# A recommender's embedding gathers from a DRAM copy of the table with 128 copies of its last row

## What was changed

A DRAM scratch `table` of 12500 + 128 rows is filled at the start: four copies of a quarter of `emb` each, put into the queue of weight loads behind k-tile 6, and 128 copies of the last row. An index beyond the table is clamped not to 12499 but to 12500 + its partition. The gathers of tiles 1 to 15 read `table`, those of tile 0 read `emb` and skip the rows out of range, over an `xb` that ScalarE filled with the last row. `progress` is gone, and the gather that put rows under the mixed k-tile's zeros is a plain load. The order of TensorE's pieces in a tile changes a little (pair sums and the next tile's group 0 one or two pieces earlier), and in tiles 0 and 1 so does the order of the weights' rounding and of the small `v` products.

```diff
-V_BEHIND = {3: 3, 6: 4, 9: 5}
+V_BEHIND = {9: 3, 10: 4, 11: 5}
+TABLE_BEHIND = 6
+COPIES = 4
+COPY_ROWS = VOCAB // COPIES
+COPY_RUN = 25
...
+STEADY = (0, "own 1", 1, 2, 3, "factor prev", 4, "own 2", "late prev", 13, 14, "own 3", 15, 16, 17, 18, 5,
+          "gram 0", 6, "gram 1", 7, "gram 2", 8, "gram 3", 9, 10, "next 0", 11, 12)
-STEADY = (0, "own 1", 1, 2, 3, "factor prev", 4, "own 2", "late prev", 13, 14, "own 3", 5, 15, 16, 17, 18, 6, 7,
-          "gram 0", 8, "gram 1", 9, "gram 2", 10, "gram 3", 11, "next 0", 12)
-FIRST = (0, 1, 2, 3, "own 1", 4, 5, 6, "v 4", "own 2", 7, 8, "v 5", "own 3", 9, 10, "gram 0", "gram 1", 11,
+FIRST = (0, 1, 2, 3, "own 1", 4, 5, 6, "own 2", "v 3", 7, 8, "v 4", "own 3", "v 5", 9, 10, "gram 0", "gram 1", 11,
          "gram 2", "gram 3", "next 0", 12)
...
-            (PART_PAD + even, left - even, row + even)]
+            (PART_PAD + even, left - even, row + even), (PART, PART_PAD - PART, PAIR_ROW0)]
...
-    return np.zeros((P, FK), np.int32)
+    return np.arange(VOCAB, VOCAB + P, dtype=np.int32).reshape(P, FK)
...
+    table = nc.dram_tensor("table_scratch", (VOCAB + P, DIM), F32, kind="Internal").ap()
...
-        idx = sb("idx", [P, 2, CATE], U32)
+        idx = idx_all[:, 0:2 * CATE].rearrange("p (x f) -> p x f", x=2)
...
+            sp.dma_start(last_row[:, :], emb[VOCAB - 1:VOCAB, :].to_broadcast([P, DIM])).then_inc(last_row_in, 16)
...
+            def table_copy(n):
+
+                part = slice(n * COPY_ROWS, (n + 1) * COPY_ROWS)
+                runs = [t[part, :].rearrange("(a r) d -> a (r d)", r=COPY_RUN) for t in (table, emb)]
+                return runs[0], runs[1], table_in[n]
...
+                if k == TABLE_BEHIND:
+                    loads += [table_copy(n) for n in range(COPIES)]
...
+                if n == 2 * IN_FLIGHT:
+                    sp.wait_ge(last_row_in, 16)
+                    sp.dma_start(table[VOCAB:VOCAB + P, :], last_row[:, :]).then_inc(last_rows_in, 16)
...
-            def rows_under_zeros():
-
-                nc.gpsimd.indirect_dma_start(
-                    out=raw_lo[EK + FT][PART:PART_PAD, :], out_offset=None, in_=W1,
-                    in_offset=bass.IndirectOffsetOnAxis(ap=rows_sb[0:PART_PAD - PART, 0:1], axis=0),
-                ).then_inc(w1_pad, 16)
-
-            def progress(x, f):
-
-                if f == 7:
-                    pool.wait_ge(f_trans, x - 1)
-                    stands_alone(pool)
-                elif f == 10:
-                    pool.wait_ge(l_trans, x - 1)
-                    stands_alone(pool)
-                elif f == 14:
-                    pool.wait_ge(trans_ready, NG * x)
-                    stands_alone(pool)
-                elif f in (21, 23, 25):
-                    pool.wait_ge(gram_ready, FILLS * (x - 1) + (f - 19) // 2)
-                    stands_alone(pool)
...
-                    if not first:
+                    if first:
+                        pool.wait_ge(filled, g + 1)
+                    else:
                         pool.wait_ge(trans_ready, NG * (x - 1) + g + 1)
                         stands_alone(pool)
                     for f in range(2 * a, 2 * b):
-                        if tied:
-                            progress(x, f)
...
+                        if first:
+                            done = nc.gpsimd.indirect_dma_start(out=to, out_offset=None, in_=emb, in_offset=at_row,
+                                                                bounds_check=VOCAB - 1, oob_is_err=False)
+                        else:
+                            done = nc.gpsimd.indirect_dma_start(out=to, out_offset=None, in_=table, in_offset=at_row)
+                        done.then_inc(gathered[g], 16)
 
             gather(0, 0, first=True)
+            for n in range(COPIES):
+                pool.wait_ge(table_in[n], 16)
+            pool.wait_ge(last_rows_in, 16)
             gather(1, 1)
-            pool.wait_ge(rows_in, 16)
-            rows_under_zeros()
...
+            def fill(g):
+
+                a, b = GROUPS[g]
+                to = xb[:, 2 * a * DIM:2 * b * DIM].rearrange("p (f d) -> p f d", d=DIM)
+                nc.scalar.copy(to, last_row[:, :].unsqueeze(1).to_broadcast([P, 2 * (b - a), DIM])).then_inc(filled, 1)
...
-                TS(to.bitcast(I32), f, 0.0, float(VOCAB - 1), ALU.max, ALU.min).then_inc(count, 1)
...
+                TS(to.bitcast(I32), f, 0.0, most, ALU.max, ALU.min).then_inc(count, 1)
+
+            index_chain(0, 0, CATE, idx[:, 0, :], float(VOCAB), idx_done)
+            dve.wait_ge(rows_in, 16)
+            nc.vector.tensor_copy(limit[:, :], rows_sb[:, :]).then_inc(idx_step, 1)
+            index_chain(4, CATE, TILES * CATE, idx_all[:, CATE:TILES * CATE], limit[:, 0:1])
```

More of the change, by code:

```diff
@@ L81 @@
 V_FIRST = (V_TILES - 1, 0, 1, 2)
-V_BEHIND = {3: 3, 6: 4, 9: 5}
+V_BEHIND = {9: 3, 10: 4, 11: 5}
+TABLE_BEHIND = 6
 V_LAST = 5
 IN_FLIGHT = 4
+COPIES = 4
+COPY_ROWS = VOCAB // COPIES
+COPY_RUN = 25
 STEADY = (0, "own 1", 1, 2, 3, "factor prev", 4, "own 2", "late prev", 13, 14, "own 3", 15, 16, 17, 18, 5,
           "gram 0", 6, "gram 1", 7, "gram 2", 8, "gram 3", 9, 10, "next 0", 11, 12)
[L89 to L92, removed]
-STEADY = (0, "own 1", 1, 2, 3, "factor prev", 4, "own 2", "late prev", 13, 14, "own 3", 5, 15, 16, 17, 18, 6, 7,
-          "gram 0", 8, "gram 1", 9, "gram 2", 10, "gram 3", 11, "next 0", 12)
-FIRST = (0, 1, 2, 3, "own 1", 4, 5, 6, "v 4", "own 2", 7, 8, "v 5", "own 3", 9, 10, "gram 0", "gram 1", 11,
+FIRST = (0, 1, 2, 3, "own 1", 4, 5, 6, "own 2", "v 3", 7, 8, "v 4", "own 3", "v 5", 9, 10, "gram 0", "gram 1", 11,
          "gram 2", "gram 3", "next 0", 12)
 SECOND = (0, 1, 2, 3, "factor prev", "own 1", "late prev", 13, 4, 14, 5, 15, 6, "own 2", 16, 17, 18, 7, "own 3", 8, 9,
-          "gram 0", 10, "gram 1", "gram 2", "gram 3", 11, "next 0", 12)
+          "gram 0", "gram 1", 10, "gram 2", "gram 3", 11, "next 0", 12)
 LAST = (0, "own 1", 1, 2, 3, "factor prev", 4, "own 2", "late prev", 13, 14, 15, "own 3", 16, 17, 18, 5,
@@ L183, in build @@
         idx_all = sb("idx_all", [P, TILES * CATE], U32)
-        idx = sb("idx", [P, 2, CATE], U32)
-        rows_sb = sb("rows_sb", [P, FK], U32)
+        idx = idx_all[:, 0:2 * CATE].rearrange("p (x f) -> p x f", x=2)
+        rows_sb = sb("rows_sb", [P, FK], I32)
+        limit = sb("limit", [P, FK])
+        last_row = sb("last_row", [P, DIM])
         ee_bc = sb("ee_bc", [P, NN])
@@ L192, in build @@
         st = sb("st", [P, 8])
-        logit = sb("logit", [P, TILES])
-        prob = sb("prob", [P, TILES])
+        logit, prob = conts_sb[:, 0:TILES], conts_sb[:, TILES:2 * TILES]
         g1_col = sb("g1_col", [P, K2])
@@ L239, in build @@
         rows_in = sem("rows_in")
+        last_row_in = sem("last_row_in")
+        filled = sem("filled")
+        table_in = [sem(f"table_in{n}") for n in range(COPIES)]
+        last_rows_in = sem("last_rows_in")
         idx_step = sem("idx_step")
@@ L243, in build @@
         w1_in = [sem(f"w1_in{k}") for k in range(KT)]
-        w1_pad = sem("w1_pad")
         v_rows_in = [sem(f"v_rows_in{n}") for n in range(V_TILES)]
@@ L404, in _, with v_load @@
         def _(sp):
+            sp.dma_start(last_row[:, :], emb[VOCAB - 1:VOCAB, :].to_broadcast([P, DIM])).then_inc(last_row_in, 16)
             sp.dma_start(e13[:, 0, :], emb[0:CONT, :]).then_inc(e13_in, 16)
             sp.dma_start(e13[:, 1, :], emb[0:CONT, :]).then_inc(e13_in, 16)
-            loads = [(v_rows(n), n * P, v_rows_in[n]) for n in V_FIRST]
+            def v_load(n):
+                return v_rows(n), W1[n * P:n * P + v_rows(n).shape[0], :], v_rows_in[n]
+            def table_copy(n):
+                part = slice(n * COPY_ROWS, (n + 1) * COPY_ROWS)
+                runs = [t[part, :].rearrange("(a r) d -> a (r d)", r=COPY_RUN) for t in (table, emb)]
+                return runs[0], runs[1], table_in[n]
+            loads = [v_load(n) for n in V_FIRST]
             for k in range(EK):
-                loads.append((raw_lo[k][:, :], (CONT + 2 * k) * DIM, w1_in[k]))
+                row = (CONT + 2 * k) * DIM
+                loads.append((raw_lo[k][:, :], W1[row:row + P, :], w1_in[k]))
                 if k in V_BEHIND:
-                    n = V_BEHIND[k]
-                    loads.append((v_rows(n), n * P, v_rows_in[n]))
+                    loads.append(v_load(V_BEHIND[k]))
+                if k == TABLE_BEHIND:
+                    loads += [table_copy(n) for n in range(COPIES)]
             sp.dma_start(raw_lo[EK + FT][PART - 1:PART, :], b1.unsqueeze(0)).then_inc(b1_in, 16)
             for s, row in feature_tiles():
-                loads.append((raw_lo[EK + s][:, :], row, w1_in[EK + s]))
-            for n, (to, row, landed) in enumerate(loads):
+                loads.append((raw_lo[EK + s][:, :], W1[row:row + P, :], w1_in[EK + s]))
+            for n, (to, of, landed) in enumerate(loads):
+                if n == 2 * IN_FLIGHT:
+                    sp.wait_ge(last_row_in, 16)
```

(98 more changed lines are left out.)

## What the kernel has to compute

```python
# BATCH 2048, CONT 13, CATE 26, VOCAB 12500, DIM 64, HID 1024
# cates: (2048, 26) int; 5 of the 26 columns are drawn below 12500, 21 of them up to about 100000
cont_emb = emb_table[:13][None, :, :] * conts[:, :, None]
cate_emb = emb_table[cates]                  # an index beyond the table reads its last row
cc = concatenate([cont_emb, cate_emb], axis=1)
gram = einsum('bfd,bgd->bfg', cc, cc)
pairs = gram[:, ROWS, COLS]                  # the 741 pairs of 39 fields
X = concatenate([cont_emb, cate_emb, pairs]) # 3237 features
X = relu(layernorm(X @ W1 + b1))
X = relu(layernorm(X @ W2 + b2))
return sigmoid(X @ Wout + bout)
```

## Where the time went without the edit

| what | value |
|---|---|
| median of 3 runs | 824.22 us (823.92 to 824.48) |
| the profiled execution | 827.61 us, its span 825.5 us |
| TensorE busy | 752.0 us, 91% |
| VectorE / ScalarE / GpSimd busy | 581.6 / 512.2 / 474.6 us |
| granted TensorE clock, mean | 0.968 of full speed |
| share of the store of `h1_row` in the chain that ended last | 10% |
| one indirect DMA on GpSimd, x416 | 976 ns |
| landing of the store of `h1_row`, x16, 512 KB | median 5.7 us |

### Its profile

The page is one execution under the profiler, slowest core; times in us unless marked ns, Lnnn a source line. Parts: engine busy times, 40 slices in busy tenths (PEclk is TensorE's granted clock), DMA queues, the critical chain, the costliest instruction groups (busy, mean ns, idle before and its releaser), DMA issues.

```text
span 825.5 us, 11922 instructions
## 1 busy us (share of the span) xinstructions
PE 752.0 (91%) x3583; PEld 603.4 (73%) x3583; DVE 581.6 (70%) x1735; ACT 512.2 (62%) x974; POOL 474.6 (57%) x451
## 2 busy tenths in 40 slices
PE   5688789899998989899899999989899999999995
PEld 1446568687787878678687877878778888888884
DVE  7448586768677686777768687786788456655668
ACT  2486686758677586767658686676767444544451
POOL 6776677577676677577667767767000243344332
PEclk9899899899999999999999999999999999999998
DMA  9999757665846568385655948657454210111000
GB/s 265 192 164 115 32 52 22 51 24 52 50 24 51 21 51 45 25 50 24 51 20 51 49 23 52 23 50 32 101 199 160 74 51 28 51 51 50 26 0 1
DMA packets 26233, 50.69 MB, mean 61 GB/s; under 512 B 10413, under 2 KB 10669, under 8 KB 26208
## 3 DMA queue, kind: packets, MB, share of 16 engines
q0 software_dynamic: 13344, 13.71, 41.7%
q1 hardware_dynamic: 10128, 27.97, 10.5%
q10 hardware_dynamic: 2736, 8.71, 2.7%
HBM read 41.96 MB, written 8.40 MB: 61 GB/s over the span
## 4 chain that ended last, share of the span: by engine, by line
PE 58%; DVE 15%; DMA 11%; POOL 7%; issue 7%; ACT 3%; ACTq 0%; DVEq 0%; POOLq 0%
PE acc L530 17%; PE acc L532 17%; PE acc L531 17%; DMA h_scratch<-h_row 10%; POOL xb L495 7%; DVE dots L1180 2%; DVE g_still L1100 2%; PE gr L596 2%; DVE dots L1172 1%; ACT h_row L831 1%; DVE cc_rows L1131 1%; DVE x_hl L1092 1%; PE gr L554 1%; DVE feats L1145 1%; PE tr L699 1%
## 5 line engine op out<-in xcount | busy, mean ns | idle before, releaser
L495 POOL DMA_INDIRECT xb<-in_L_rec_emb_table,idx x416 | 405.8, 976 | 170.7 <-issue 122.7
L530 PE MATMUL acc<-w_hi,x_hl 128*128 128x512 f32 x416 | 179.5, 432 | 33.5 <-DVE x_hl L1092 31.9
L532 PE MATMUL acc<-w_hi,x_hl 128*128 128x512 f32 x416 | 169.0, 406 | 0.0
L531 PE MATMUL acc<-w_lo,x_hl 128*128 128x512 f32 x416 | 168.6, 405 | 0.0
L514 POOL TENSOR_TENSOR raw_lo<-raw_lo,raw_hi 128x1024 f32<-128x1024 f32 x14 | 33.5, 2396 | 162.7 <-ACT raw_lo L978 155.6
L530 PEld LDWEIGHTS acc<-w_hi,x_hl 128*128 128x128 f32 x416 | 82.1, 197 | 56.0 <-DVE x_hl L1092 33.4
L530 PE MATMUL acc<-w_hi 128*128 128x512 f32 x256 | 101.2, 395 | 0.0
L532 PE MATMUL acc<-w_hi,w_lo 128*128 128x512 f32 x256 | 100.0, 391 | 0.0
L531 PE MATMUL acc<-w_lo,w_hi 128*128 128x512 f32 x256 | 99.6, 389 | 0.0
L779 ACT CAST g_still<-x_hl 64x384 fp32r<-64x384 f32 (+1 forms) x128 | 96.8, 757 | 2.5
L532 PEld LDWEIGHTS acc<-w_hi,x_hl 128*128 128x128 f32 x416 | 81.8, 197 | 19.1
(11 more groups left out here) (119 smaller groups left out, 1282.4 us busy)
## 6 DMA issues: line engine op xcount, KB each, us to landing
raw_lo<-in_L_rec_W SPq DMA_DIRECT2D x26, 512.0 KB, 9.0
h_scratch<-h_row ACTq DMA_DIRECT2D x16, 512.0 KB, 5.7
raw_hi<-h_scratch SPq DMA_DIRECT2D x16, 512.0 KB, 3.7
xb<-in_L_rec_emb_table,idx POOLq DMA_INDIRECT x416, 4.6
raw_hi<-in_L_rec_W SPq DMA_DIRECT2D x6, 512.0 KB, 7.6
raw_hi<-in_L_rec_b SPq DMA_DIRECT2D x1, 512.0 KB, 4.2
raw_hi<-in_L_rec_ln_g SPq DMA_DIRECT2D x1, 512.0 KB, 5.1
raw_hi<-in_L_rec_ln_b SPq DMA_DIRECT2D x1, 512.0 KB, 5.9
```

Source lines behind the costliest of these rows:

```text
L495: nc.gpsimd.indirect_dma_start(out=xb[:, f * DIM:(f + 1) * DIM], out_offset=None, in_=emb, in_offset=bass.IndirectOffsetOnAxis(ap=idx[:, p ...
L530: nc.tensor.matmul(o, a, w, start=first, stop=False)
L531: nc.tensor.matmul(o, a, v, start=False, stop=False)
L532: return nc.tensor.matmul(o, b, w, start=False, stop=last)
```

## Measured

Faster: a run takes 5.8% less time than it did.

The kernel after the change takes 776.98 us (median of 8 runs, 775.17 to 779.67) against 824.35 us (821.96 to 828.38) for the kernel before in the same comparison: a ratio of 0.9422, 95% interval 0.94 to 0.9444, or 47 us less. The profiled execution has a span of 771.3 us and a mean granted clock of 0.982.

What follows compares the result with a forecast made beforehand. The prediction took the kernel as bound by TensorE, but not fully, with VectorE's wait for the store behind TensorE's wait for the split. Steady tiles and start summed to 824 - 12 - 5 = 807 us, range 793 to 826 us.

Steps and rivals of the forecast that it cites:

- The order of pieces: Steady tiles: no size of its own; earlier transpose of the next tile's group 0 helps TensorE's 1.9 us wait.
- One contended address made the gathers dear: Gather queue: most of the gathers' price is one address; spread over 128, the 41.7% share falls by about half.
- What the cheaper gathers are worth: Steady tiles: the store lands earlier, VectorE's 1.5 us wait a tile nearly goes; 14 us over 13 tiles.
- TensorE's wait: Steady tiles: of TensorE's 1.9 us wait a tile, some 1.1 us goes, over 13 tiles 14 us.
- GpSimd's six waits: Steady tiles: taking them out moves gathers nearer to the store, which costs back perhaps 2 us in all.
- The start: First two tiles: cheaper gathers and shorter TensorE waits against a 12 us table copy and new weight waits; net 5 us gained.

## Afterwards

### Why the prediction was wrong in size

The forecast was 807 us (793 to 826), 17 us less than before; the kernel took 777.0 us, 47 us less. The direction was right, the size was not.

The main cause of the gain is the order of TensorE's pieces in the steady tiles. Set alone into the kernel before, it took the time from 823.9 to 789.6 us (ratio 0.9572, interval 0.9548 to 0.9597), 35 of the 47 us. All the rest of the change without it gave 29 us (795.5 us, ratio 0.9645); all these gains go by the ratios. 35 + 29 = 64 us is more than the 47 of both: they shorten the same ring and overlap by 17 us.

- **The order of pieces was given no term.** The prediction named only that the next tile's group 0 is transposed earlier and that this "helps the same wait". This is the step that failed. The prediction put VectorE's lateness down to the store alone, 1.5 us a tile, and left out VectorE's longer waits for TensorE, 2.3 and 1.7 us a tile. The new order puts 12 and not 14 k-tiles ahead of pair sums 0 (the first quarter of a tile's pair sums), and the last piece of the former tile's sums one earlier; a k-tile takes 1.37 us (six matmuls 0.23 us apart). VectorE finishes the norm only behind pair sums 0, and the store, the turn of the pair sums and the split of the next group hang on that; so the ring from one pair sums 0 to the next loses up to 2 x 1.37 = 2.7 us, 36 us in 13 tiles. With the order alone a tile went from 35.3 to 32.9 us, and those two waits to 1.0 and 0.4 us. No kernel separates the earlier pair sums from the earlier transpose of group 0. But in the kernel before, from 230 to 560 us, VectorE came to each of its nine splits of group 0 without a wait for the transposed values, so the transpose was not what it lacked.
- **One contended address made the gathers dear: right, and more so than said.** Forecast was a queue share cut by half; it went from 41.7% to 7.2%, from 0.83 to 0.13 us of all engines for a gather (0.072 x 771.3 / 416). With the clamp to the one row put back in the kernel after, the share was 45.9%, so the address does it. The Trainium skill, DMA: Bandwidth & Descriptors, section "Why small descriptors are slow (HBM only)", counts 3 of the 11 cycles of a 256-byte descriptor, 27%, as overhead. No run here varied the size, but 7.2 against 45.9% with equal packets shows that the size is not what made them slow here.
- **What the cheaper gathers are worth: right in kind, it depends on the order.** The store's landing fell from 5.7 to 2.9 us and VectorE's 1.5 us wait a tile went, as forecast. Forecast was 14 us. Under the new order putting the single row back cost only 6 us by the medians (782.6 against 777.0), 10 by the ratios. Under the old order the addresses, the new start and the missing waits together gave 29 us, and the tile fell by 1.5 us, 22 us in 15 tiles. The forecast lies between these two. No kernel has the addresses alone under the old order.
- **TensorE's wait was taken as the most that a tile could give back.** The prediction took 1.1 of a 1.9 us wait. The tile lost 3.0 us: nearly all of TensorE's idle time (2.3 to 0.4 us a tile) and 1.0 us of its busy time. For behind the longer waits TensorE ran slowly, as the matmuls of the kernel before (start, us, line, idle before) show:

```profile
334.87 0.53 PE L530 MATMUL acc<-w_hi,x_hl 128*128 128x512 f32 x1 [3.13 <-DVE x_hl L1092]
335.21 0.62 PE L531 MATMUL acc<-w_lo,x_hl 128*128 128x512 f32 x1
335.63 0.63 PE L532 MATMUL acc<-w_hi,x_hl 128*128 128x512 f32 x1
...
338.97 0.40 PE L530 MATMUL acc<-w_hi,x_hl 128*128 128x512 f32 x1
339.20 0.40 PE L531 MATMUL acc<-w_lo,x_hl 128*128 128x512 f32 x1
```

  After 3.13 us of idleness the starts are 0.42 to 0.43 us apart from 335.2 to 337.3 us, and 0.23 us apart from 338.7 us on; the granted clock from 334 to 337 us was 0.70, part of the stretch at the lower of the two levels, 1.2 and 2.4 GHz. So this wait cost what it lasted and, by my estimate, some 1.5 us more. Not every wait did: from 230 to 530 us slow starts follow the waits of 3.13, 3.14, 2.00 and 1.96 us, and none follow those of 1.48, 1.25, 1.20 and 1.09 us. By the Trainium skill, TensorE: Matmul & The Clock Gate, section "Part 1: The HAM clock gate (the "warmup" mystery)", the array falls to 1.2 GHz when it has been idle; the trace agrees behind those four waits.
- **GpSimd's six waits: forecast to cost 2 us by their absence.** Put back, they made no difference (776.5 against 777.0 us). The 22.5 us that GpSimd stood at them before came from TensorE's late tiles: 19.5 us of them were waits for the transposes of pair features, and with TensorE's new order alone, the waits still in place, these were gone.
- **The start: forecast 5 us.** In the profiles the first store came 9.6 us earlier (109.5 to 99.9 us), although TensorE's first transpose waited 7.6 us for gathers beside the copy. No kernel isolates the start. The one with the new order alone and the one with everything new but the addresses and GpSimd's waits differ mainly in it, 0.9572 against 0.9522, and these intervals overlap. Its part, some 4 us, stays an estimate. All six profiled executions with the new start have their first store at 99.6 to 104.5 us; the two with the old start have it at 109.5 and 118.0 us.
- **Why the two gains do not add.** With both, the ring no longer bounds the tile. From 140 to 330 us TensorE is busy all of the time, and a tile takes the 32.1 us of its own work. GpSimd issues 80 gathers in 100 us, 1.25 us each, 26 of them 32.5 us, with no wait over 0.3 us, and so falls behind; from 345 us on TensorE waits for gathers, up to 1.0 us a tile, and a tile takes 32.8 us. Either half alone brings the tile to 32.9 us (the order) or 33.8 us (the rest), so the second finds little left.

### What to carry to other kernels

When a tile is a ring of latencies through several engines and a store, read from the chain of waits which pieces stand ahead of the instruction that the ring passes, and move pieces that it does not need behind it: two matmul pieces moved were worth more here (35 us) than 35 to 39% of the DMA engines' time set free (29 us, and that with the new start). Give a reordering in a diff a term of its own (pieces moved x time of a piece x tiles), even where the change is named after something else. And when two parts shorten one ring, look for the next bounds first (here TensorE's own 32.1 us and GpSimd's 26 issues, 32.5 us): the gains stop there and do not add.

### What the runs showed of the hardware that was not expected

- Gathers of 256-byte rows of which 71% ask for one DRAM address took 45.9% of the 16 DMA engines' time; with those spread over 4 neighbouring rows (1 KB) 7.5%, over 128 rows 7.2%. Four rows were enough here. The landing of a gather went from a median of 6.3 to 2.4 us, that of a 512 KB store beside it from 6.1 to 2.9 us (one row against 128).
- Crowded DMA engines do not slow GpSimd's issue in the steady tiles: 80 or 81 instructions of GpSimd in 100 us at a DMA share of 0.75 as at 0.15. At the start of the kernel after one gather held it for 5.54 us, from 15.7 us on, while weights and the table's copy moved, 441 GB/s in all; the next ones took 1.00 us again. Why is not shown.
- An indirect DMA with a bounds check took GpSimd 0.997 us at the median and one without 0.944 us.
- The same start can differ between executions: the kernels before and with the new order alone have the same code up to tile 2, and their first stores came at 109.5 and 118.0 us (in executions of 827.6 and 799.6 us).
